# Stores of the second group's expert tiles: from SyncE's queue to GpSimd's, between its gathers

**Profile.** One profiled execution on the slowest core, in us unless ns is written; L12 is line 12 of the kernel. 1 busy time (PEld: TensorE's weight loads), 2 busy tenths in 40 slices (PEclk: granted clock), 3 DMA queues, 4 the chain that ended last, 5 costly groups with the idle time before them and its releaser, 6 DMA issues. The chain is left out here.

```text
span 926.0 us, 17664 instructions
## 1 busy us (share of the span) xinstructions
PE 715.1 (77%) x4917; PEld 649.4 (70%) x4917; DVE 610.6 (66%) x2368; ACT 583.1 (63%) x1684; POOL 289.1 (31%) x337
## 2 busy tenths in 40 slices
PE   4899999999988889998778798587640699999600
PEld 4798888988878878887678798476530488788400
DVE  3467777677666566667758657578841577877358
ACT  2377777677557567777668697355410488888645
POOL 0000111112101110111055117207875056656773
PEclk9999889899789899999999999799955799999855
DMA  8311019500011322344377631013521745330063
GB/s 252 120 52 53 19 52 242 164 19 21 21 65 60 134 82 100 117 147 170 123 251 226 209 115 48 26 35 115 155 97 49 222 128 174 112 87 19 27 177 97
DMA packets 115338, 101.44 MB, mean 110 GB/s; under 512 B 13700, under 2 KB 95965, under 8 KB 114734
## 3 DMA queue, kind: packets, MB, share of 16 engines
q1 hardware_dynamic: 101436, 82.67, 28.8%
q0 software_dynamic: 7936, 15.01, 5.3%
q10 hardware_dynamic: 5874, 2.68, 1.1%
HBM read 39.32 MB, written 37.10 MB: 83 GB/s over the span
## 5 line engine op out<-in xcount | busy, mean ns | idle before, releaser
L1178 DVE TENSOR_TENSOR g_lo<-g_f,g_hi 128x256 fp32r<-128x256 f32 x384 | 158.7, 419 | 18.5 <-ACT g_hi L1056 17.6
L767 POOL DMA_INDIRECT moe_rows<-raw,pos_all x52 | 52.5, 1010 | 359.4 <-DVE pos_all L1280 266.2
L1053 ACT ACTIVATE g_f<-bank,vecT 128x256 f32<-128x256 f32 x288 | 140.5, 488 | 20.5 <-PE bank L350 18.9
L1056 ACT ACTIVATE g_hi<-bank,vecT 128x256 fp32r<-128x256 f32 x288 | 142.3, 494 | 0.0
L348 PE MATMUL bank<-g_hi,w_hi 128*128 128x256 f32 (+1 forms) x384 | 124.2, 323 | 4.3 <-DVE raw L1209 2.8
L349 PE MATMUL bank<-g_lo,w_hi 128*128 128x256 f32 (+1 forms) x384 | 119.2, 311 | 0.0
L350 PE MATMUL bank<-g_hi,w_lo 128*128 128x256 f32 (+1 forms) x384 | 119.1, 310 | 0.0
L2079 POOL DMA_INDIRECT result_rows<-yrow,dest x80 | 82.4, 1031 | 22.3 <-issue 22.0
L2197 ACT ACTIVATE g_f<-bank,b1c 128x512 f32<-128x512 f32 (+1 forms) x96 | 59.6, 620 | 44.4 <-PE bank L350 42.6
L348 PEld LDWEIGHTS bank<-g_hi,w_hi 128*128 128x128 f32 x384 | 76.5, 199 | 13.4 <-DVE g_lo L2301 7.1
L1020 ACT ACTIVATE tr<-bank 128x32 f32<-128x32 f32 x128 | 25.6, 200 | 89.6 <-PE bank L826 89.5
(11 more groups left out here) (338 smaller groups left out, 2238.2 us busy)
## 6 DMA issues: line engine op xcount, KB each, us to landing
dw_hi<-w_hi SPq DMA_DIRECT2D x48, 256.0 KB
dw_lo<-w_lo SPq DMA_DIRECT2D x48, 256.0 KB
slot_rows<-hs SPq DMA_DIRECT2D x8, 645.0 KB, 14.0
slot_rows<-slot_rows SPq DMA_DIRECT2D x8, 645.0 KB, 5.8
raw<-moe_rows SPq DMA_DIRECT2D x40, 128.0 KB
moe_out<-raw SPq DMA_DIRECT2D x40, 128.0 KB, 2.3
result_rows<-hs SPq DMA_DIRECT2D x8, 512.0 KB, 6.8
raw<-in_L_ffn_fc_w SPq DMA_DIRECT2D x16, 256.0 KB
```

The source lines that it names most:

```text
L1053: act.activation(gf(u), src, ACT.Gelu, bias=h1_bias(u), scale=0.5).then_inc(hidden_done, 1)
L1056: act.activation(ghi(u), src, ACT.Gelu, bias=h1_bias(u), scale=0.5).then_inc(hidden_done, 1)
L1178: dve.tensor_tensor(glo(u), gf(u), ghi(u), ALU.subtract).then_inc(lo_done, 1)
```

**Starting point.**

| What | Value |
|---|---|
| Median of three runs | 937.58 us (935.93 to 938.66) |
| The profiled execution | 927.77 us, span 926.0 us |
| TensorE busy | 715.1 us (77%) |
| VectorE busy | 610.6 us (66%) |
| ScalarE busy | 583.1 us (63%) |
| GpSimd busy | 289.1 us (31%) |
| Gathers of results, L784 on GpSimd | 52, 1028 ns each |
| Stores of tiles, L687 on SyncE's queue | 40, 128 KB each, 2.3 us to landing |

**Computes.**

```python
sh = _gelu(jnp.einsum('td,sdh->sth', xf, sW1) + sb1[:, None, :])
shared = jnp.einsum('sth,shd->std', sh, sW2) + sb2[:, None, :]
shared = shared.mean(axis=0)
gates = xf @ rW + rb
topk_vals, topk_idx = jax.lax.top_k(gates, TOP_K)
topk_probs = jax.nn.softmax(topk_vals, axis=-1)
onehot = topk_idx[:, :, None] == jnp.arange(NUM_EXPERTS)[None, None, :]
w = jnp.sum(topk_probs[:, :, None] * onehot, axis=1)
h = _gelu(jnp.einsum('td,edh->eth', xf, W1) + b1[:, None, :])
y = jnp.einsum('eth,ehd->etd', h, W2) + b2[:, None, :]
moe = jnp.einsum('te,etd->td', w, y)
return (shared + moe).reshape(B, L, D)
```

**Change tried.** The 19 stores of the second group's tiles are issued by GpSimd and counted by semaphores of their own. GpSimd's list of work is now merged by slots: the gather of first-group chunk k stands at its weighing slot, 18 + 8k, and the store of tile i at slot 4i + 13. So two stores stand ahead of the first gather, and two between each gather and the next. The stores of the first group stay where they were, and the gathers of the second group come after all stores.

```diff
-                        if k >= 4:
+                        if 4 <= k < NJG + 4:
                             tile_out(k - 4)
...
                     if c == GROUPS[g][0]:
-                        done = (NJG, NJ)[g]
-                        gp.wait_ge(y_stored[0], 16 * ((done + 1) // 2))
-                        gp.wait_ge(y_stored[1], 16 * (done // 2))
+                        for i in range(2):
+                            of_g = 16 * sum(j % 2 == i for j in range(*((0, NJG), (NJG, NJ))[g]))
+                            gp.wait_ge((y_stored, y_sent)[g][i], of_g)
                         gp.wait_ge(table_ready, OUT_STEPS * (g + 1))
...
+                def tile_out(j):
+
+                    gp.wait_ge(yrow_ready, j + 1)
+                    kind, i = JOBS[j][1:]
+                    row = (i if kind == "s" else E + i) * CH
+                    gp.dma_start(moe_out[1][row:row + CH, :].rearrange("(n p) c -> p n c", p=P), yrow[j % 2].rearrange("p (n c) -> p n c", c=P)).then_inc(y_sent[j % 2], 16)
+
                 gp.wait_ge(zeroed, 16 * 2 * E)
-                for c in SPARSE:
+                for s in range(PLAN.n):
+                    if s in PLAN.mix and group_of(PLAN.mix[s]) == 0:
+                        gather(PLAN.mix[s])
+                    if s - 2 in PLAN.back and PLAN.back[s - 2] >= NJG:
+                        tile_out(PLAN.back[s - 2])
+                for c in range(*GROUPS[1]):
                     gather(c)
...
                     dve.wait_ge(back_acc, j + 1)
-                    atleast(dve, y_stored[j % 2], 16 * (j // 2))
+                    if j - 2 >= NJG:
+                        dve.wait_ge(y_sent[j % 2], 16 * sum(i % 2 == j % 2 for i in range(NJG, j)))
+                    else:
+                        atleast(dve, y_stored[j % 2], 16 * (j // 2))
```

More of the change, by code:

```diff
@@ L467, in phase_scan @@
         rows_in = [sem(f"moe_rows_in{i}") for i in range(2)]; dw1_in = [sem(f"dw1_in{i}") for i in range(2)]; dw2_in = [sem(f"dw2_in{i}") for i in range(2)]
-        db_in = [sem(f"db_in{i}") for i in range(4)]; y_stored = [sem(f"y_stored{i}") for i in range(2)]
+        db_in = [sem(f"db_in{i}") for i in range(4)]; y_stored = [sem(f"y_stored{i}") for i in range(2)]; y_sent = [sem(f"y_sent{i}") for i in range(2)]
         yg_in = [sem(f"yg_in{i}") for i in range(2)]; weighed = sem("weighed"); mix_acc = sem("mix_acc"); mixed = sem("mixed")
```

**After the run.** New time over old: 1.041, so slower.

The changed kernel takes 976.89 us (median of 10 runs, 965.39 to 981.92), the kernel before 936.33 us (10 runs beside them, 930.78 to 938.66). The medians differ by 40.6 us. The ratio is 1.041 with a 95% interval of 1.037 to 1.046.

What follows compares the result with a forecast made beforehand. It took VectorE, and TensorE with it, to stand still for gathers queued behind stores on GpSimd. Six cycles at 5.6 us more (34), about 4 at the first chunk, perhaps 2 back: net about +36, 973 us, between 958 and 988.

Steps and rivals of the forecast that it cites:

- some 6.8 us at each of seven weighings: Second group's tiles: VectorE stands still this long for gathers placed behind stores on GpSimd, and TensorE with it.
- From the start of the copy to the weighing of the gathered chunk: First part of each cycle: 0.4 us for VectorE's copy, 1 for the store, 7.2 for the gather.
- The estimate for the store's issue on GpSimd: On GpSimd, ahead of each gather: issuing a store takes about 1 us, like one gather's issue.
- From a weighing to the copy that releases the next gather: Rest of each cycle on VectorE: 5.5 us, making a cycle 14.1 us against 8.5 before.
- 34 had been forecast: Six cycles between the seven weighings: 5.6 us more each, 34 us more in all.
- At the first chunk: The first weighing of the stretch: about 4 us more than before.
- the time after the last weighing: End of the second group's tiles: the freer SyncE queue gives back perhaps 2 us.
- The forecast of about 930 us: Opposite case: gather stalls vanish in slack, freed SyncE queue removes most tile-row waits; about 930 us; faster given 4%.

**Why the prediction was right in direction and size, and which term was too small.**

The prediction was 973 us, from 958 to 988; the kernel took 976.9 us. The main cause is the one it named: in GpSimd's list each gather of a first-group chunk now stands behind the store of a tile whose result VectorE copies only two slots (1.8 us in the kernel before; a slot is one unit of the plan) before it must weigh that chunk. A gather takes 7.1 us from its start until its data can be weighed, so VectorE waits seven times, 46.9 us in all, and TensorE with it, 45.7 us. The forecast had some 6.8 us at each of seven weighings, and it measured 6.7. With nothing changed but the gathers placed 12 slots earlier, and all stores left on GpSimd, the kernel took 928.0 us. With the stores put back on SyncE's queue and only the gathers held in the changed order, it took 972.5 us.

Step by step, against a profile of the changed kernel:

- From the start of the copy to the weighing of the gathered chunk it reckoned 0.4 us for the copy, 1 for the store and 7.2 for the gathers, 8.6 us. The mean of the six cycles is 8.60 us. The estimate for the store's issue on GpSimd, taken from a gather's 1.0 us, met 1.04 us from the store's start to the gather's.
- From a weighing to the copy that releases the next gather it reckoned 5.5 us, from one cycle of the kernel before. This is the term that failed: it measured 6.83 us on average (6.2 to 7.5). The 5.5 us was taken where TensorE's granted clock was 1.00. Behind the new waits of some 7 us TensorE started again at 1.2 GHz, and in these stretches the granted clock was 0.54 to 0.68. So a cycle takes 15.4 us and not 14.1, and six cycles 92.5 us. That is 41.6 us more than the 50.9 before, where 34 had been forecast.
- At the first chunk it forecast 4 us. From the first copy to the first weighing took 16.5 us and before 12.5, 4.0 more.
- For the time after the last weighing it forecast 2 us back. The time to the last copy fell from 19.8 to 17.6 us, 2.3 us back. For this term and the one before it the forecast gave no working, so that they came out is no proof of its reasons.
- Sum of the stretch: 41.6 + 4.0 - 2.3 = 43.4 us, rounded, where the forecast was +36; the medians differ by 40.6 us. The two profiled runs differ by more than the medians, as the one of the kernel before took 927.8 us, under its median of 936.3 us.

The benefit of the move is real but was hidden. The forecast of about 930 us, for the case that the gathers were not held up, described another kernel well: with the gathers 12 slots earlier the time was 928.0 us, 7.7 us under the kernel before in the same session. There VectorE's waits for stored buffers fell from 6.3 to 0.7 us and TensorE's for tile rows from 10.9 to 6.8 us. The reason given for it was so only in part: it named the waits for tile rows, of which more than half stayed, and left out those for stored buffers, which nearly all went. In the changed kernel most of both went too (3.4 us of waits for tile rows were left), but only into the longer ones for gathered data.

What the lower clock costs can be read from stretches that hold the same 33 matmuls. With the stores on GpSimd and the gathers only 4 slots earlier (947.3 us) TensorE was at the full clock behind two of its waits, and from the weighing to the second copy after it took 5.38 and 5.37 us there. In the changed kernel, where that copy is the one that releases the next gather, it took 6.83 us on average. Six times the difference is some 8.7 us, as an estimate. TensorE's busy time for its 517 matmuls in the whole stretch grew by about as much, from 68.3 to 77.4 us.

Against the kernel before, though, these six stretches gained only 1.7 us: they had taken 6.55 us on average there, four of them lengthened, mostly by waits for tile rows or stored buffers, which the changed kernel mostly lost. The other 40.0 of the 41.6 us lie between the copy and the weighing, 8.60 us where it had been 1.94. So the gathers' place in the list is the main cause, and the clock took back more than the vanished waits gave in these stretches.

**What to carry to other kernels.**

An engine that issues DMAs in order is a queue with a position for each, so an instruction that waits for a fresh result also holds back everything behind it, even what had been ready for long. When work is merged into such a list, place each piece by when it must be issued (use minus the whole latency, here 7.1 us of gather and 1.04 us of store, where two slots last 1.8 us), and not by the slot where its data is used. An idle time that a change opens on TensorE can cost more than its length (here some 1.5 us more behind each wait of about 7 us), so take the length of work behind it from rows at the clock that it will have there.

**What the runs showed of the hardware.**

- A plain store of 128 x 256 float32 from GpSimd's queue shows 0.71 to 0.81 us in the trace, and the next DMA of that queue starts 1.04 us after it, against 1.3 us for a gather of 128 rows. The store is the cheaper of the two for GpSimd, though it moves twice the bytes (128 x 256 against 128 x 128 elements).
- After its pauses of about 7 us TensorE came back at the lower clock: matmuls 0.21 us apart at first and 0.12 us later. The same 33 matmuls and what hangs on them took 6.2 to 7.5 us there, and 5.4 us where the granted clock was 1.00, also behind waits of 2.9 and 3.4 us. That price behind a wait was in no term of the forecast.
